# A decoder layer's expert stage in three phases, with 512-column tiles over both batches

### Which function is being tuned?

```
x = layernorm(x + self_attention(x))
x = layernorm(x + cross_attention(x, ctx, ctx, mask))       # 16 heads
top_w, top_i = top_k(x @ gate_w + gate_b, 2)
combine = (softmax(top_w)[:, :, None] * one_hot(top_i, 8)).sum(1)
out = 0
for e in range(8):
    h = gelu(x @ w1[e] + b1[e])                              # 128 -> 512
    out = out + combine[:, e:e+1] * (h @ w2[e] + b2[e])      # 512 -> 128
x = layernorm(x + out + gelu(x @ ws1 + bs1) @ ws2 + bs2)
```

### Which lines change?

- The 72 units become 36 steps of 512 columns in three phases. Phase one: the shared expert and experts 0 to 2 for batch 0, each step two hidden chunks of 256 tokens. Phase two: experts 3 to 7 for both batches at once, each step one chunk of 512 tokens, so that a weight is loaded once for both. Phase three: the first four groups for batch 1, with the shared expert last.
- `up` runs three steps ahead of `down`, and there are three slots for the split hidden tiles. VectorE makes all low parts and some of the high ones; GpSimd makes none.
- All weights are split within the attention rounds, from three raw buffers instead of five. The value products of the last but one group of heads end in the last rounds; the bias of the cross-attention's output is added to the residual by GpSimd, once for all, instead of by a matmul.
- b2 is added by a matmul into the shared expert's sum, in PSUM. In batch 1's last group no weight is multiplied: one addition, two transposes into another bank, and the norm.

The lines that go out are those of the listing above; of most functions the diff shows what comes in.

```diff
-RAW = 5
+RAW = 3
...
-IN_STEPS = 15
-AHEAD = 6
-LAG = 4
+AHEAD = 3
+FIRST = 4
+SLOTS = 3
...
+        groups = [(o, 0, 1) for o in range(FIRST)] + [(o, 0, 2) for o in range(FIRST, EX)] \
+            + [(o, 1, 1) for o in list(range(1, FIRST)) + [0]]
+        steps = [(g, hc) for g in range(len(groups)) for hc in range(0, HC, 3 - groups[g][2])]
+        last_step = {g: k for k, (g, hc) in enumerate(steps)}
+        TOTAL = len(steps)
+        SECOND = 2 * FIRST
+        THIRD = SECOND + HC * (EX - FIRST)
+        FINAL = len(groups) - 1
...
+        def by_vector(s):
+            return s % 4 == 0 if s < SECOND else s % HC == 0 if s < THIRD else s % 2 == 1
...
+        chunks = {1: (0,), 2: (1,), 3: (2,), 4: (3,), 5: (4, 5), 6: (6,), 7: (7, 8), 8: (9,), 9: (10, 11), 10: (12,),
+                  11: (13, 14), 12: (15,), 13: (16,), 14: (17,)}
...
-                for e in range(0, E, 2):
-                    if b:
-
-                        sp.wait_ge(mul_done, e + 2)
+                for e in (0, 2, 4, 6) if b == 0 else (2, 4, 6, 0):
...
+                if r == 4:
+                    pool.wait_ge(turn_full, full("x1_t0"))
+                    pool.wait_ge(a_full, a_no["x1_t1"] + 1)
+                    pool.tensor_tensor(x1[:, :, :], x1[:, :, :], rw("bo").unsqueeze(1).broadcast_to([P, NT, P]), ALU.add)\
+                        .then_inc(base_ready, 1)
...
-            for u in range(UNITS):
-                if u % 2 == 0:
-
-                    pool.wait_ge(high_by_v, u // 2 + 1)
-                    if u >= 4:
-                        pool.wait_ge(down_done, u - 3)
-                    pool.tensor_tensor(h_low[:, u % 4, :], hs(u), h_high[:, u % 4, :].bitcast(F32),
-                                       ALU.subtract).then_inc(low_by_g, 1)
...
+            def hidden(s):
+                g, hc = steps[s]
+                o, b, n = groups[g]
+                act.wait_ge(up_ready, s + 1)
+                if s >= 4:
+                    act.wait_ge(low_ready, s - 3)
+                for k in range(3 - n):
+                    w = n * S
+                    at_ = COL["b1"][0] + order[o] * HC + hc + k
+                    act.activation(hs(s)[:, k * w:(k + 1) * w], bank[s % 4][:, k * w:(k + 1) * w], ACT.Gelu,
+                                   bias=col[:, at_:at_ + 1]).then_inc(gelu_done, 1)
+            def hidden_high(s):
+                if by_vector(s):
+                    return
+                act.wait_ge(gelu_done, gelus(s))
+                if s >= SLOTS:
+                    act.wait_ge(down_done, s - SLOTS + 1)
+                act.activation(h_high[:, s % SLOTS, :], hs(s), ACT.Copy).then_inc(high_by_a, 1)
...
+            for s in range(TOTAL):
+                if s == 2:
+                    act.wait_ge(pv_ready, STEPS)
+                hidden(s)
+                if s:
+                    hidden_high(s - 1)
+                if s == 0:
+                    take_values(STEPS - 1)
+                if s == 1:
+                    act.wait_ge(comb0_full, 1)
+                    act.activation(comb_t[0:EX, :], bank[7][0:EX, 0:S], ACT.Copy).then_inc(comb0_free, 1)
+                if s == 2:
+                    act.wait_ge(turn_full, full("att2_t1"))
+                    act.activation(att2_t[:, :], turn[:, 0:S], ACT.Identity, bias=bv_col[:, :]).then_inc(turn_free, 1)
+                if s == 5:
+                    act.wait_ge(turn_full, full("x2_t1"))
+                    take_x2(1, turn[:, 0:S], turn_free)
+                if s == SECOND + 2:
+                    act.wait_ge(comb_stored, 16)
+                    act.wait_ge(down_done, last_step[0] + 1)
+                    take("comb_t1", comb_t[0:EX, :], turn[0:EX, 0:S])
+            hidden_high(TOTAL - 1)
...
+            def up(s):
+                g, hc = steps[s]
+                o, b, n = groups[g]
+                if s >= 4:
+                    pe.wait_ge(gelu_done, gelus(s - 4))
+                if s < THIRD:
                     pe.wait_ge(wl_ready, 2 * o + 1)
+                if s in (0, SECOND):
+                    pe.wait_ge(x2l_ready, s // SECOND + 1)
+                for i in range(3 - n):
+                    w = slice((hc + i) * P, (hc + i + 1) * P)
+                    cols = slice(i * n * S, (i + 1) * n * S)
+                    for k, (lhs, rhs) in enumerate(((w_high, x2h), (w_high, x2l), (w_low, x2h))):
+                        mm = pe.matmul(bank[s % 4][:, cols], lhs[2 * o][:, w],
+                                       rhs[:, b:b + n, :].rearrange("p b n -> p (b n)"), start=(k == 0), stop=(k == 2))
                 mm.then_inc(up_ready, 1)
...
+            def down(s):
+                g, hc = steps[s]
+                o, b, n = groups[g]
+                if s < THIRD:
                     pe.wait_ge(wl_ready, 2 * o + 2)
+                if hc == 0 and g >= 3:
+                    pe.wait_ge(mul_done, g - 2)
+                wait_high(s)
+                width = n * S
+                for lhs, rhs in ((w_high, h_high), (w_low, h_high), (w_high, h_low)):
+                    if rhs is h_low:
+                        pe.wait_ge(low_ready, s + 1)
+                    for i in range(3 - n):
+                        end = rhs is h_low and i == 2 - n
+                        mm = pe.matmul(down_bank(g)[:, 0:width], lhs[2 * o + 1][:, (hc + i) * P:(hc + i + 1) * P],
+                                       rhs[:, s % SLOTS, i * width:(i + 1) * width],
+                                       start=(hc == 0 and i == 0 and lhs is w_high and rhs is h_high),
+                                       stop=(end and s == last_step[g] and o > 0), skip_group_check=(o == 0))
+                if s in (last_step[0], last_step[FINAL]):
+                    pe.wait_ge(in_b2, 16)
+                    pe.wait_ge(comb0_free, 1)
+                    if g:
+                        pe.wait_ge(turn_free, full("comb_t1"))
+                    mm = pe.matmul(down_bank(g)[:, 0:S], b2r[:, :], comb_t[0:EX, :], start=False, stop=True,
+                                   skip_group_check=True)
                 mm.then_inc(down_done, 1)
...
+            def turn_last():
+                pe.wait_ge(acc_done, len(groups))
                 for q in range(QT):
+                    mm = pe.transpose(bank[0][:, q * P:(q + 1) * P], acc[:, 1, q * P:(q + 1) * P], ident)
+                mm.then_inc(fin_full, 1)
...
+            pe.wait_ge(v_free, max(k for k in v_no.values() if k % 3 == 0) + 1)
+            up(0)
+            for k in range(KT):
+                values(STEPS - 1, k)
             pe.wait_ge(v_free, len(v_tiles))
+            pe.wait_ge(comb_ready, 1)
+            for q in range(QT):
+                mm = pe.transpose(bank[7][0:EX, q * P:(q + 1) * P], comb[:, q, :], ident)
+            mm.then_inc(comb0_full, 1)
+            up(1)
+            turn_other("o7")
             pe.wait_ge(a_free, len(a_tiles))
             up(2)
+            between = {1: "wo1", 3: "x2_t1", 4: "gate1", SECOND: "comb_t1", THIRD + 3: "fin0"}
+            for s in range(TOTAL):
+                if steps[s][0] == 2 and s == last_step[1] + 1:
+                    pe.wait_ge(comb0_free, 1)
+                down(s)
+                if s == 0:
+                    turn_other("att2_t1")
+                if s in between:
+                    turn_other(between[s])
+                if s + AHEAD < TOTAL:
+                    up(s + AHEAD)
+            turn_last()
...
+            def accumulate(g):
+                o, b, n = groups[g]
+                e = order[o]
+                both_ = slice(b, b + n)
+                dve.wait_ge(down_done, last_step[g] + 1)
+                src = down_bank(g)[:, 0:n * S].rearrange("p (b n) -> p b n", b=n)
+                if g == 0:
+                    dve.tensor_tensor(acc[:, 0, :], down_bank(g)[:, 0:S], x2_t[:, 0, :], ALU.add).then_inc(mul_done, 1)
+                    return
...
+                if g == FINAL:
+                    dve.wait_ge(acc_done, acc_no[0])
+                    dve.tensor_tensor(acc[:, 1, :], down_bank(g)[:, 0:S], acc[:, 1, :], ALU.add).then_inc(acc_done, 1)
+                    return
+                for k in range(b, b + n):
+                    dve.wait_ge(cb_ready[k][e // 2], 16)
+                if acc_no[0]:
+                    dve.wait_ge(acc_done, acc_no[0])
+                dve.tensor_tensor(tmp[:, both_, :], src, cb[:, both_, e, :], ALU.mult).then_inc(mul_done, 1)
...
+            def hidden_low(s):
+                if s >= SLOTS:
+                    dve.wait_ge(down_done, s - SLOTS + 1)
+                if by_vector(s):
+                    dve.wait_ge(high_by_v, v_highs(s))
                 else:
+                    dve.wait_ge(high_by_a, s + 1 - v_highs(s))
+                dve.tensor_tensor(h_low[:, s % SLOTS, :], hs(s), h_high[:, s % SLOTS, :].bitcast(F32),
+                                  ALU.subtract).then_inc(low_ready, 1)
+            for s in range(TOTAL):
+                if s == TOTAL - 1:
```

(210 more changed lines are left out.)

94 lines of the change are left out of this document (19 added, 75 removed).

### Where does the old version spend its time?

The page is one execution under the profiler, slowest core; times in us unless marked ns, Lnnn a source line. Parts: engine busy times, 40 slices in busy tenths (PEclk is TensorE's granted clock), DMA queues, the critical chain, the costliest instruction groups (busy, mean ns, idle before and its releaser), DMA issues.

```text
span 164.5 us, 3893 instructions
## 1 busy us (share of the span) xinstructions
PE 145.1 (88%) x1271; PEld 96.7 (59%) x1272; DVE 130.0 (79%) x373; ACT 108.9 (66%) x247; POOL 80.5 (49%) x130
## 2 busy tenths in 40 slices
PE   6995989888989999999999899977894999999940
PEld 5363677333432333334333599867893999899920
DVE  6598668999588878887969159898989558899972
ACT  3136777667676876868587998945672688688700
POOL 7067101125783546464547445878453356436521
PEclk9999999999999999999999999999999599999996
DMA  5960434950123332222222015000000440100001
GB/s 159 240 266 0 191 105 139 230 186 14 56 66 79 85 92 73 64 68 64 64 68 64 4 56 203 2 4 0 0 0 0 102 159 4 32 4 0 0 0 32
DMA packets 7188, 12.23 MB, mean 74 GB/s; under 512 B 809, under 2 KB 2946, under 8 KB 7170
## 3 DMA queue, kind: packets, MB, share of 16 engines
q1 hardware_dynamic: 7170, 12.00, 24.0%
HBM read 10.93 MB, written 1.06 MB: 73 GB/s over the span
## 4 chain that ended last, share of the span: by engine, by line
PE 44%; DVE 23%; issue 15%; POOL 7%; ACT 5%; DMA 3%; POOLq 1%; SPq 0%; DVEq 0%; ACTq 0%
PE bank L924 9%; PE bank L939 8%; PE bank L819 5%; DVE region_j L1139 5%; DVE h_parts L1270 4%; PE bank L801 3%; PE bank L807 3%; DMA row<-rows 3%; PE bank L781 3%; PE bank L663 2%; PE bank L683 2%; DVE region_m L1261 2%; PE bank L676 2%; DVE region_p L1036 2%; POOL h_parts L442 1%
## 5 line engine op out<-in xcount | busy, mean ns | idle before, releaser
L1139 DVE CUSTOM_DVE_ANT_0 region_j<-bank,mbias 128x512 bf16<-128x512 f32 x64 | 41.5, 688 | 10.1 <-PE bank L781 9.4
L573 ACT ACTIVATE region_p<-bank 128x512 f32<-128x512 f32 x64 | 34.8, 600 | 15.1 <-PE bank L807 14.8
L939 PE MATMUL bank<-h_parts,split 128*128 128x256 f32 x216 | 38.8, 290 | 1.0 <-POOL h_parts L442 0.9
L924 PE MATMUL bank<-x_parts,split 128*128 128x256 f32 x216 | 38.8, 292 | 0.0
L939 PEld LDWEIGHTS bank<-h_parts,split 128*128 128x128 f32 x216 | 31.9, 197 | 1.9 <-POOL h_parts L442 1.5
L924 PEld LDWEIGHTS bank<-x_parts,split 128*128 128x128 f32 x216 | 31.4, 196 | 1.1 <-issue 0.8
L397 POOL TENSOR_TENSOR split<-raw,split 128x512 fp32r<-128x512 f32 x18 | 23.2, 1290 | 2.7 <-ACT split L491 2.5
L617 ACT ACTIVATE region_p<-bank,col 128x256 f32<-128x256 f32 x36 | 16.7, 466 | 7.6 <-PE bank L924 7.4
L442 POOL TENSOR_TENSOR h_parts<-region_m,h_parts 128x256 fp32r<-128x256 f32 x18 | 14.1, 782 | 14.6 <-DVE h_parts L1270 14.6
L819 PE MATMUL bank<-region_p,vx 128*16 128x256 f32 x256 | 19.4, 384 | 0.4 <-ACT region_x L510 0.3
L405 POOL CAST qx<-rowmax 128x4 bf16<-128x4 f32 x16 | 3.3, 207 | 33.4 <-DVE rowmax L1139 33.4
(11 more groups left out here) (147 smaller groups left out, 238.7 us busy)
## 6 DMA issues: line engine op xcount, KB each, us to landing
raw<-w SPq DMA_DIRECT2D x18, 256.0 KB, 2.7
region_p<-weights SPq DMA_DIRECT2D x8, 256.0 KB, 3.9
heads<-region_p SPq DMA_DIRECT2D x1, 768.0 KB, 3.3
kx<-heads SPq DMA_DIRECT2D x12, 64.0 KB
region_p<-ctx_w SPq DMA_DIRECT2D x1, 640.0 KB, 6.3
kx<-heads SPq DMA_DIRECT2D x12, 48.0 KB
region_m<-mask SPq DMA_DIRECT2D x1, 512.0 KB, 7.6
region_x<-x_t_w SPq DMA_DIRECT2D x1, 320.0 KB, 3.0
```

The source lines that it names most:

```text
L573: act.activation(pt[:, (2 * r + s) % (2 * GH), 512 * j:512 * j + 512], a_bank(("T", r, j, s))[:, :], ACT.Exp, scale=HEAD_SCALE).then_inc(a ...
L924: mm = pe.matmul(bank[u % 4][:, 0:S], lhs[2 * o][:, w], rhs[:, b, :], start=(k == 0), stop=(k == 2))
L939: mm = pe.matmul(down_bank(n)[:, 0:S], lhs[2 * o + 1][:, w], rhs[:, u % 4, :], start=(hc == 0 and k == 0), stop=(hc == HC - 1 and k == 2))
L1139: dve.tensor_tensor_reduce(junk[:, n % 4, :], v_bank(("S", r, q, s))[:, :], mbias[:, q, :], 1.0, LOWEST, ALU.add, ALU.max, rowmax[:, 2 * b ...
```

### How long did it take before?

| | us |
|---|---|
| median of 3 runs | 168.29 |
| the runs | 166.68 to 168.59 |
| the profiled execution: its time | 166.38 |
| the profiled execution: its span | 164.5 |

### Did it help?

New time over old: 1.020, so slower.

The changed kernel took 171.30 us (median, 169.61 to 171.80) against 167.85 us of the kernel before: 1.020 times as long, 95% interval 1.0117 to 1.0283. The forecast was 162.3 us. The profiled execution took 169.61 us and spans 167.7.

The account below looks back on a forecast made before the run. The prediction took TensorE's pace to bound the feed-forward part wherever uninterrupted, with 10.8 us of interruptions and clock. Savings of 3.5, 1.5, 0.5 and 0.5 us make 6: 168.3 - 6 = 162.3 us, range 158.5 to 167.

Parts of the forecast that it names:

- four savings: Whole kernel: 3.5 us of waits, 1.5 us of TensorE columns, 0.5 us at attention's handover, 0.5 us in the tail.
- The wide steps are a matter of instruction time alone: Hidden tiles: narrow pairs pay fixed time twice (GELU 0.469, subtraction 0.483 us); one wide instruction costs about 1.5 times one.
- Of the wait for batch 1's norm and router between 105 and 130 us, 3.5 us go: Feed-forward: of 10.8 us of interruptions and clock, 2 are clock, 5.3 of the other 8.8 stay; 3.5 saved.
- the 10.8 us that it shared out: Feed-forward stage: 62.6 us against 51.8 us for 432 matmuls; the 10.8 us between are interruptions and clock.
- the eight steps: Early feed-forward: batch 1's chain falls into eight steps with only three ahead; not fitting would cost TensorE 6 us more waiting.
- TensorE gains 1.5 us by wide columns: Feed-forward: 120 matmuls of 512 columns replace 240 of 256; 2 us at most, 1.5 us booked.
- 0.5 us at the handover: Handover from attention to the feed-forward part: 0.5 us saved.
- 0.5 us in the tail: Tail: 0.5 us saved, as a multiplication goes away before the 3.27 us stretch that ends the chain.
- VectorE and GpSimd no longer run against each other: Hidden tiles: VectorE takes over GpSimd's subtractions, 0.79 us each, so the two stop running against each other.
- The strongest way to a loss: Batch 1's norm and router overflow eight steps, clock falls twice as long, weight splitting delays attention: 172 us; slower 0.09.

### Why was the prediction wrong?

The main cause of the outcome: in the changed kernel the low part of the hidden tile comes too late for TensorE, in every second step of the phase that takes both batches at once and in some behind it: ten waits of 0.5 us. (Each hidden tile is split, behind its GELU, into a high part and a low part; TensorE's second product of a step, `down`, needs the low part for its last matmuls.) ScalarE makes a step's high part only behind the next step's GELU, that GELU waits for TensorE, and a lead of three steps does not cover the detour. With nothing but ScalarE's order changed (the high part behind its own GELU from the second phase on) the kernel took 163.37 us instead of 169.93, with the kernel before at 166.63 on the same chip; with a lead of four steps and the order untouched it took 164.66 beside 166.22. Either one removes these waits from the trace and, by the medians, makes the change a gain of 1 to 2%; the ranges of runs overlap with those of the kernel before, so this small gain is less sure than the distance of 6.6 us.

The prediction put 168.3 us down to 162.3 by four savings and no new cost; for a tile's way through the engines' queues it had no term. Point by point:

- *The wide steps are a matter of instruction time alone* (one wide instruction about 1.5 times a narrow one): the times were right (688 ns for the GELU, 691 ns for the subtraction, 1.47 and 1.43 times the narrow ones), the step that follows from them failed. The forecast reckoned with the instructions' times and booked no wait between them. The engines do have room: ScalarE is busy 8.6 of 13 us in the phase of both batches, VectorE 8.5. But the forecast did not follow one tile from GELU to high part to low part through the in-order queues. A high part made one step behind its GELU should come about 0.72 us later with narrow tiles, an estimate from the time of one unit on TensorE; with wide ones it came 1.8 us later (GELU done at 129.55, high part from 131.37), while the lead stayed at about six narrow units' time. The Trainium skill, Perfetto Trace Analysis, section Optimizing Scalar/DVE Operations, says of engines that aren't saturated but cause bubbles on others that breaking up instructions may let work finish sooner. The trace shows such bubbles beside engines two thirds busy; no run here broke an instruction up, and another order or a longer lead was enough.
- *Of the wait for batch 1's norm and router between 105 and 130 us, 3.5 us go*: failed, mis-sized. TensorE's stretch of few matmuls moved to 105 to 114 us, with matmuls at half the clock behind it as before (1.20 us for three in place of 0.70, granted clock 0.50). From the first `down` to the same number of columns the changed kernel needed 35.3 us instead of 35.7; without the four late low parts in that stretch (2.0 us), and with the wide columns (0.4) taken off, 1.9 us were saved there, and about 1 us of that is small products that went from the stretch. So some 0.9 us of waits went, not 3.5. Leaving the router out is worth 1.9% to the kernel before and about as much to the changed one, some 3 us each, so the router's share of that price was not saved. (The forecast let the stage before end at 157.5 us; its last product ends at 158.32, so the 10.8 us that it shared out were 11.6.) The forecast named the eight steps as the danger and still booked a saving without a chain that showed it.
- *TensorE gains 1.5 us by wide columns*: right in size, once the waits are gone. 40 products at 0.68 instead of 0.72 us are 1.6 us; in the changed kernel as it is, at 0.70, 0.8.
- *0.5 us at the handover*: right in direction, and more than that: the first `up` starts at 89.68 instead of 90.41 us, the first `down` at 94.74 instead of 95.97.
- *0.5 us in the tail*: wrong in sign. A multiplication of 0.42 us went, but the product with b2 came behind the last expert product; the last transposes begin 1.14 us behind that product instead of 0.98, and take 0.69 us instead of 0.44, at a granted clock of 0.50 instead of 1.00. The end behind the last product grew from 6.2 to 6.6 us. The timeline of the changed kernel's end:

```profile
156.09 1.91 PE L974 MATMUL bank<-h_parts,split 128*128 128x256 f32 x10 [0.35 <-DVE h_parts L1312]
...
158.46 0.50 PE L974 MATMUL bank<-h_parts,split 128*128 128x256 f32 x2 [0.46 <-DVE h_parts L1322]
...
159.68 0.74 PE L974 MATMUL bank<-h_parts,split 128*128 128x256 f32 x4 [0.72 <-DVE h_parts L1312]
...
160.61 0.50 PE L974 MATMUL bank<-h_parts,split 128*128 128x256 f32 x2 [0.20 <-DVE h_parts L1322]
...
161.04 0.69 PE L983 MATMUL bank<-region_t,b2r 9*128 9x256 f32 x2
161.78 0.42 DVE L1282 TENSOR_TENSOR region_m<-bank,region_m 128x256 f32<-128x256 f32 x1 [1.22 <-PE bank L983]
...
162.25 0.69 PE L991 MATMUL bank<-col,region_m 128*128 128x128 f32 x2 [0.52 <-DVE region_m L1282]
```

  The two b2 matmuls (L983) stand between the last product and the last addition; the brackets show TensorE's waits for VectorE ahead of them, 1.7 us in all against 0.42 us of such waits in the kernel before. These waits make most of a further 1.8 us that the changed kernel lost in its last steps, for which the forecast had no term. Neither the place of b2 nor these waits was tried by itself.
- *VectorE and GpSimd no longer run against each other*: seen. The 512-column cast of the changed kernel takes 0.42 us, while the 256-column casts of the kernel before took from 0.28 to 0.83. No run shows what that was worth by itself; in the phase of both batches VectorE was busy only two thirds of the time, and its own waits there were for ScalarE.

The strongest way to a loss was named wrongly as well: 172 us by batch 1's router. Its time was near the measured one by luck: the router costs both kernels alike, and attention was not delayed by the extra weight splitting (the expert stage began 0.7 us earlier).

What stays open: the even steps bring the kernel to 1 to 2% below the kernel before, not the 3.6% forecast. The traces put the rest into batch 1's chain, of which only the router was left out in a run, and into the last steps of the expert stage, where TensorE waits for VectorE's parts even with the order changed; those were changed in no run.

### What carries over to other kernels?

When tiles get wider, count the lead anew: follow one tile through every queue that it passes, with the queue's order, and compare that latency with the time that the producer runs ahead; engine loads per step don't show it. A queue that serves step s behind a wait of step s + 1 ties the older work to the newer one's producer. A long busy row of TensorE may hold waits inside a product: look for one matmul standing apart in the chain.

### What did the hardware show beyond that?

VectorE's 512-column subtraction of two fp32 tiles took 690 and 691 ns in the mean of the changed kernel's two groups of 18. The Trainium skill, VectorE: DVE Perf Modes, section The TRN2 errata, gives (N + 151) / 0.96 ns for such an addition and 691 ns for 512: the trace agrees.

The granted clock from 115 to 120 us in the changed kernel was 0.77 in the mean, and 0.50, the lower level of 1.2 GHz, from 114 to 117 us, after TensorE had stood still for 1.6 us up to 112.3 us in a stretch with few matmuls. With batch 1's router left out the clock did not fall in the expert stage of either kernel, up to its tail. Three wide matmuls took 1.17 to 1.28 us at the lower level against 0.70, about 1.6 us over the three products from 113.88 us.
